# Two feed-forward and two mixer layers in one launch: input loaded in halves, first weight tile on its own, output stored in four parts

## What was changed

X is loaded in two halves, each with its own semaphore; the first tile of W0 is loaded ahead of the scales and the other five tiles. In stage 0 VectorE converts the first tile, then makes XL, then converts the other tiles. GpSimd fills the ring buffer by buffer (gate, up and output weights of one tile, then of the next). In the second layer the sums of squares of the first token half stand between the two halves of the last output products. The output is stored in four parts of two tiles, each when its tiles are scaled, and the last barrier is gone.

```diff
@@ -294,7 +294,9 @@
         def ln_vector(dve, call, xn):
 
             halves = (range(0, TILES // 2), range(TILES // 2, TILES))
-            for half in halves:
+            for n, half in enumerate(halves):
+                if call == 0:
+                    dve.wait_ge(sem(f"x_loaded{n}"), 16)
                 for t in half:
                     vs.step(dve.bn_stats(stats[:, t, :], X[:, t, :]))
                 vs.wait(dve)
@@ -378,8 +380,10 @@
 
                 gs.step(pool.memset(SQA, 0.0))
                 gs.wait(pool)
-            for down in (False, True):
-                for par in range(2):
+            for par in range(2):
+                if stage == 0:
+                    pool.wait_ge(sem("w0_made"), par + 1)
+                for down in (False, True):
                     ffn_ring(pool, par, layer, par, Ticks(pool, c0 + par, [-2]), down)
 
             def body(k):
@@ -432,9 +436,18 @@
                                                start=(k == 0 and part is XH), stop=(k == DK - 1 and part is XL))
                     mm.then_inc(sem(f"gu_ready{n}"), 1)
 
-            def down(c, par, tick):
+            def sums(n):
+                pe.wait_ge(sem(f"sq_added{n}"), c0 - 2 * J0 + J + CREDIT)
+                for t in range(4 * n, 4 * n + 4):
+                    mm = pe.matmul(ps[:, 4, t:t + 1], SQA[:, n, (t % 4) * P:(t % 4 + 1) * P],
+                                   ones[:, 0:1], start=True, stop=True)
+                return mm
+
+            def down(c, par, tick, last=False):
                 pe.wait_ge(sem("ring_down"), tick.at(0))
                 for n in range(2):
+                    if last and n:
+                        sums(0)
                     pe.wait_ge(sem(f"lo_ready{n}"), tick.at(0))
                     for t in range(4 * n, 4 * n + 4):
                         for part in (HH, HL):
@@ -456,15 +469,9 @@
                 body(k)
             gate_up(c0 + J - 1, 1, Ticks(pe, c0 + J - 1, [-1, 0]))
             down(c0 + J - 2, 0, Ticks(pe, c0 + J - 2, [0]))
-            down(c0 + J - 1, 1, Ticks(pe, c0 + J - 1, [0]))
+            down(c0 + J - 1, 1, Ticks(pe, c0 + J - 1, [0]), last=(J == J1))
             if J == J1:
-
-                for n in range(2):
-                    pe.wait_ge(sem(f"sq_added{n}"), c0 - 2 * J0 + J + CREDIT)
-                for t in range(TILES):
-                    mm = pe.matmul(ps[:, 4, t:t + 1], SQA[:, t // 4, (t % 4) * P:(t % 4 + 1) * P],
-                                   ones[:, 0:1], start=True, stop=True)
-                mm.then_inc(sem("ssq_ready"), 1)
+                sums(1).then_inc(sem("ssq_ready"), 1)
 
         def ffn_scalar(act, stage):
             c0, J = J_OF[stage]
@@ -507,13 +514,16 @@
             split = SPLITS[stage]
             ln_vector(dve, stage, XN)
             if stage == 0:
+                dve.wait_ge(sem("w0_first"), 16)
+                dve.tensor_scalar(W0F[:, 0, :], W0[:, 0, :], -ZERO_POINT, None, ALU.add).then_inc(sem("w0_made"), 1)
+            for n in range(2):
+                ln_split_vector(dve, stage, split, n)
+            if stage == 0:
                 dve.wait_ge(sem("w0_loaded"), 48)
-                vs.step(dve.tensor_scalar(W0F, W0[:, :, :], -ZERO_POINT, None, ALU.add))
+                dve.tensor_scalar(W0F[:, 1:J0, :], W0[:, 1:J0, :], -ZERO_POINT, None,
+                                  ALU.add).then_inc(sem("w0_made"), 1)
                 vs.step(dve.tensor_scalar(sD[:, :], sD[:, :], 0.5, None, ALU.mult))
                 vs.wait(dve)
-                dve.sem_inc(sem("w0_made"), 1)
-            for n in range(2):
-                ln_split_vector(dve, stage, split, n)
 
             def tile(c, j, par):
                 t = Ticks(dve, c, [0, -1] + ([-2 * J0 - 1] if layer else [-2]))
@@ -557,8 +567,12 @@
                 vs.step(dve.tensor_scalar(irms[:, :], rstd[:, :], 0.5, None, ALU.mult))
                 vs.wait(dve)
                 for t in range(TILES):
-                    vs.step(dve.scalar_tensor_tensor(X[:, t, :], ps[:, t // 2, (t % 2) * DIM:(t % 2 + 1) * DIM],
-                                                     irms[:, t:t + 1], X[:, t, :], ALU.mult, ALU.add))
+                    ins = dve.scalar_tensor_tensor(X[:, t, :], ps[:, t // 2, (t % 2) * DIM:(t % 2 + 1) * DIM],
+                                                   irms[:, t:t + 1], X[:, t, :], ALU.mult, ALU.add)
+                    if stage == 5:
+                        ins.then_inc(sem("out_ready"), 1)
+                    else:
+                        vs.step(ins)
             vs.wait(dve)
 
         def rms_pool(pool, call):
@@ -1790,9 +1804,13 @@
 
         @block.sync
         def _(sp):
-            sp.dma_start(X[:, :, :], a["x"].rearrange("(t p) d -> p t d", p=P)).then_inc(sem("x_loaded"), 16)
-            sp.dma_start(W0[:, :, :], a["w0"]).then_inc(sem("w0_loaded"), 16)
+            rows = a["x"].rearrange("(t p) d -> p t d", p=P)
+            for n in range(2):
+                half = slice(n * TILES // 2, (n + 1) * TILES // 2)
+                sp.dma_start(X[:, half, :], rows[:, half, :]).then_inc(sem(f"x_loaded{n}"), 16)
+            sp.dma_start(W0[:, 0, :], a["w0"][:, 0, :]).then_inc(sem("w0_first"), 16)
             sp.dma_start(sGU[:, :, :], a["s_gu"]).then_inc(sem("w0_loaded"), 16)
+            sp.dma_start(W0[:, 1:J0, :], a["w0"][:, 1:J0, :]).then_inc(sem("w0_loaded"), 16)
             sp.dma_start(sD[:, :], a["s_down"].unsqueeze(0).broadcast_to([P, DIM])).then_inc(sem("w0_loaded"), 16)
 
             early = J0 * NS // C1
@@ -1823,9 +1841,12 @@
             if stages > 4:
                 mix_sync(sp)
             barrier(sp, 5)
-            barrier(sp, 6)
-            sp.dma_start(a["out"].rearrange("(t p) d -> p t d", p=P), X[:, :, :]).then_inc(sem("out_stored"), 16)
-            sp.wait_ge(sem("out_stored"), 16)
+            rows = a["out"].rearrange("(t p) d -> p t d", p=P)
+            for q in range(4):
+                pair = slice(2 * q, 2 * q + 2)
+                sp.wait_ge(sem("out_ready"), 2 * (q + 1))
+                sp.dma_start(rows[:, pair, :], X[:, pair, :]).then_inc(sem("out_stored"), 16)
+            sp.wait_ge(sem("out_stored"), 16 * 4)
 
         @block.gpsimd
         def _(pool):
@@ -1846,7 +1867,6 @@
             pool.tensor_copy(identb[:, :], ident[:, :])
             pool.drain().then_inc(sem("const_ready"), 1)
             ln_pool(pool, 0)
-            pool.wait_ge(sem("w0_made"), 1)
             ffn_pool(pool, 0)
             barrier(pool, 1)
             pool.memset(BD, 0.0).then_inc(sem("bd_zero"), 1)
@@ -1871,7 +1891,6 @@
                 ln_pool(pool, 5)
                 ffn_pool(pool, 5)
                 rms_pool(pool, 1)
-            barrier(pool, 6)
 
         @block.scalar
         def _(act):
@@ -1893,13 +1912,11 @@
             barrier(act, 5)
             if stages > 5:
                 ffn_scalar(act, 5)
-            barrier(act, 6)
 
         @block.vector
         def _(dve):
             credits(dve, "vector")
             dve.wait_ge(sem("const_ready"), 1)
-            dve.wait_ge(sem("x_loaded"), 16)
             ffn_vector(dve, 0)
             barrier(dve, 1)
             if stages > 1:
@@ -1917,7 +1934,6 @@
             barrier(dve, 5)
             if stages > 5:
                 ffn_vector(dve, 5)
-            barrier(dve, 6)
 
         @block.tensor
         def _(pe):
@@ -1940,7 +1956,6 @@
             barrier(pe, 5)
             if stages > 5:
                 ffn_tensor(pe, 5)
-            barrier(pe, 6)
 
 
 def layouts(i):
```

## The computation

```python
x = x + 0.5 * ffn0(ln(x))       # stage 0, 8-bit weights with a zero point, 704 hidden
x = x + attention(ln(x))        # stage 1
x = x + 0.5 * ffn0(ln(x))       # stage 2
x = x + 0.5 * ffn1(ln(x))       # stage 3, ternary weights, 1024 hidden
x = x + ssd_mixer(ln(x))        # stage 4
x = x + 0.5 * ffn1(ln(x))       # stage 5

def ffn0(x):
    h = silu(x @ ((wq_gate - 128) * s_gate[:, None]).T) * (x @ ((wq_up - 128) * s_up[:, None]).T)
    return h @ ((wq_down - 128) * s_down[:, None]).T

def ffn1(x):
    h = silu(x @ ternary(w_gate).T) * (x @ ternary(w_up).T)
    return (h * rsqrt(mean(h * h) + eps)) @ ternary(w_proj).T
```

## Where the time went without the edit

| what | value |
|---|---|
| time, median of three | 950.01 us (948.43 to 950.02) |
| the profiled execution's own time | 947.57 us |
| its span in the trace | 945.8 us |
| busy share PE, DVE, ACT | 86%, 74%, 67% |
| granted TensorE clock, mean | 0.93 |
| first gate product starts | 18.31 us |
| last scaling of an output tile starts as a group of eight | 937.66 us, takes 3.23 us |
| the store is issued | 940.96 us |

### Its profile

One profiled execution on the slowest core, in us unless ns is written; L12 is line 12 of the kernel. 1 busy time (PEld: TensorE's weight loads), 2 busy tenths in 40 slices (PEclk: granted clock), 3 DMA queues, 4 the chain that ended last, 5 costly groups with the idle time before them and its releaser, 6 DMA issues. The chain is left out here.

```text
span 945.8 us, 18405 instructions
## 1 busy us (share of the span) xinstructions
PE 817.4 (86%) x5355; PEld 678.5 (72%) x5360; DVE 702.6 (74%) x1295; ACT 630.8 (67%) x1082; POOL 292.4 (31%) x292
## 2 busy tenths in 40 slices
PE   4847687858958489999999999999999999998695
PEld 3744475757845478888888888888888888887584
DVE  4997955886465368787888888788787887886744
ACT  2743751746624568788787888868788787885472
POOL 2441001435643212222222222322222222222474
PEclk9988868979977679999999999999999999999798
DMA  6002651000010322222222222222222222210001
GB/s 216 0 3 73 90 71 67 0 1 1 0 45 0 81 68 89 75 87 73 84 88 75 89 78 90 74 81 87 77 87 72 84 86 76 88 62 32 1 0 44
DMA packets 72131, 59.05 MB, mean 62 GB/s; under 512 B 37600, under 2 KB 53728, under 8 KB 71968
## 3 DMA queue, kind: packets, MB, share of 16 engines
q1 hardware_dynamic: 70732, 57.08, 20.5%
q10 hardware_dynamic: 1364, 1.53, 0.6%
HBM read 54.13 MB, written 4.46 MB: 62 GB/s over the span
## 5 line engine op out<-in xcount | busy, mean ns | idle before, releaser
L1699 DVE SCALAR_TENSOR_TENSOR arena<-ps,arena 128x511 f32<-128x511 f32 (+2 forms) x192 | 143.9, 749 | 83.9 <-ACT arena L1510 68.4
L1656 POOL TENSOR_TENSOR arena<-arena 128x512 f32<-128x512 f32 x64 | 81.7, 1276 | 216.5 <-DVE arena L1707 203.8
L1638 POOL TENSOR_TENSOR HL<-arena,HH 128x512 fp32r<-128x512 f32 x64 | 69.9, 1093 | 192.5 <-DVE arena L1707 170.7
L1435 PE MATMUL ps<-arena 128*128 128x256 f32 x512 | 127.4, 391 | 0.6 <-DVE arena L1749 0.6
L1378 PE MATMUL ps<-XH,HH 128*128 128x512 f32 x256 | 114.8, 448 | 3.6 <-POOL HL L1638 3.6
L1516 ACT ACTIVATE arena<-ps 128x512 f32<-128x512 f32 x128 | 76.0, 594 | 54.1 <-PE ps L1399 54.1
L1435 PEld LDWEIGHTS ps<-arena 128*128 128x128 f32 x512 | 91.6, 188 | 22.9 <-DVE arena L1749 6.8
L429 PE MATMUL ps<-XH,ring 128*128 128x512 f32 x224 | 89.9, 401 | 14.5 <-DVE arena L525 10.6
L1378 PE MATMUL ps<-XL,HH 128*128 128x512 f32 x256 | 102.2, 399 | 0.0
L1378 PE MATMUL ps<-XH,HL 128*128 128x512 f32 x256 | 101.8, 398 | 0.0
L1416 PE MATMUL ps<-arena 128*128 128x128 f32 x768 | 96.1, 275 | 1.4 <-DVE arena L1728 1.4
(11 more groups left out here) (219 smaller groups left out, 1806.5 us busy)
## 6 DMA issues: line engine op xcount, KB each, us to landing
arena<-in_w_zx SPq DMA_DIRECT2D x64, 256.0 KB, 2.8
arena<-cs_rows SPq DMA_DIRECT2D x64, 256.0 KB
arena<-in_w_out SPq DMA_DIRECT2D x64, 128.0 KB, 9.1
W<-in_w SPq DMA_DIRECT2D x1, 2304.0 KB, 10.4
arena<-in_w_gu SPq DMA_DIRECT2D x1, 1536.0 KB, 15.4
feature_rows<-arena SPq DMA_DIRECT2D x8, 192.0 KB, 2.6
arena<-feature_rows SPq DMA_DIRECT2D x24, 64.0 KB, 3.1
X<-in_x SPq DMA_DIRECT2D x1, 1024.0 KB, 5.8
```

What stands on the lines that cost most here:

```text
L1435: mm = pe.matmul(ps[:, BO0 + c // 2, (c % 2) * DIM:(c % 2 + 1) * DIM], YG[:, u % 2, c * P:(c + 1) * P], WOS[:, u % 2, :], start=False, sto ...
L1638: pool.tensor_tensor(WL[:, u % 2, :, :], WZX[:, u % 2, :, :], WH[:, u % 2, :, :].bitcast(fp32), ALU.subtract).then_inc(sem("m_wl"), 1)
L1656: pool.tensor_tensor(YA[:, back, :], YA[:, back, :], YQ[:, u % 2, :], ALU.add).then_inc(sem("m_ya"), 1)
L1699: dve.scalar_tensor_tensor(CV[:, u, s:SEQ], ps[:, BX, 0:SEQ - s], CVP[:, ds(t.tile(front, u), 1), TAPS - 1 - s:TAPS - s].squeeze(1), CV[:, ...
```

## Measured

New time over old: 0.9935, so faster.

The changed kernel takes 944.22 us (median of 13 runs, 938.87 to 945.78), the kernel before 950.02 us (13 runs, 945.62 to 953.77). The ratio is 0.9935 with a 95% interval of 0.9918 to 0.9953: by the ratio, 6.2 us faster, between 4.5 and 7.8. The time lies 0.7 us from the forecast of 943.5 us, but the gain does not come from where the forecast had most of it. All ratios here go by the fast runs alone; one of the 23 runs of the kernel before beside experiments 1 to 4 took 4396.57 us and is not among them.

A forecast was written before the change was run, and what follows sets the result against it. The prediction took stage 0 to be bound by VectorE, which simply starts earlier, and savings at the ends to carry over whole: 3.6 + 0.8 + 2.1 = 6.5 us, 950.0 to 943.5 us, range 941.2 to 946.8.

The forecast's parts named there:

- the head: Start of the program: first gate product 4.3 us earlier, ScalarE then held by the ternary weights; 3.6 us gained.
- the sums: Second-layer stage ends: half the sums move into PE's 0.41 us wait, 0.4 us gained in two stages, 0.8 us.
- the store: End of the program: three quarters stored while VectorE still scales, so the last 256 KB land 2.1 us earlier.
- 3 us of transfer: End of the program: of the one store's 4.5 us behind the last scaling, some 3 us are transfer.
- The step that failed: Stage 0 after ScalarE's start: VectorE, busy almost without a gap, bounds it and simply starts earlier, keeping 3.6 us.
- the strongest way to the other side: Start and shifted stages: slower loads leave no gain, TensorE's clock stays low longer; about 951 us, slower given 0.02.
- nothing is altered between the ends: Between the program's ends, apart from second-layer feed-forward stage ends: no change, so savings at an end carry over whole.

The follow-up runs named there:

- experiments 1 to 4: Kernel before with only the new start (0.9996), or only sums and store changed (0.9935); changed kernel with ScalarE's wait moved (0.9868), or twenty zeroing products added (943.27 us).

## Afterwards

### Why the time was right and one term of its sum was wrong

**The total.** Forecast were 943.5 us, measured 944.22 us; the gain forecast was 6.5 us, measured by the ratio 6.2 us (4.5 to 7.8). But the three terms were 3.6 us at the head, 0.8 us from the sums and 2.1 us from the store. The head's term failed, and the sums' was half of what they gave.

**The main cause of the measured gain** is the store in four parts at the end of the program, 2.36 us by the trace, and the sums of squares that moved in between the last output products, 0.8 us in each of two stages. With these alone on the kernel before, and the head as before, the ratio was 0.9935 (0.9910 to 0.9961), the same as for the whole change. With the head's part alone (X in halves, the first weight tile ahead) it was 0.9996 (0.9969 to 1.0022).

**The store: right.** The forecast was 2.1 us, since three quarters of the output would be stored while VectorE still scales. The span ended 4.91 us after the last scaling before and 2.55 us after it with four parts: 2.36 us. A store of 256 KB lands 2.2 us after its issue (median of the four), where 1 MB took 4.5 us: 2.3 us for three quarters of the bytes, by estimate 3.1 us for all of them, as the forecast's 3 us of transfer had it. The barrier that went with the change can have cost 0.07 us at most, the time between the last scaling and the store's issue before. The Trainium skill (DMA: Bandwidth & Descriptors, Anatomy of one DMA — SWDGE (gpsimd) path) fits a DMA issued on GpSimd's path by about 2.0 us fixed plus the bytes at 436 GB/s, which gives an estimate of 2.6 us for 256 KB and of 4.4 for 1 MB; these stores are issued on SyncE's queue, and their measured 2.2 and 4.5 us lie near it and decide.

**The sums: right mechanism, half the size.** The forecast was that 0.96 us of the sums would move into a gap of 0.41 us and delay the products by 0.55, for 0.4 us a stage. Measured from the start of the last tile's first HL remainder to the reading of the sums it was 5.69 us before and 4.88 after, 0.8 us, in the last stage; in the other second-layer stage it was 5.98 and 4.88, but 5.68 in a trace without the moved sums, so 0.8 to 1.1 us there. The first half's sums took 1.05 us and the products behind them started 0.37 us later than before (1.97 us after the last tile's first output product, for 1.60), not 0.55. Behind the products the remaining eight records took 0.95 us and not 1.92, and started about 0.2 us sooner after the first of these products (1.03 us, for 1.23), which the forecast didn't count: 0.97 + 0.20 - 0.37 = 0.8 us.

**The head: wrong step.** Two things were forecast rightly: the first gate product near 14 us (13.52, from 18.31), and that ScalarE would then be held by the ternary weights, at about 18.4 us (19.36). The step that failed was that these remaining 3.6 us would carry through the rest of the stage because VectorE bounds it. The forecast named a slower load of the ternary weights and a clock that stays low for longer as the strongest way to the other side, but its sum had nothing for either, and both came. The lead shrank like this:

- 4.79 us at the first gate product.
- 2.76 us at ScalarE's first table load. It waits for a load of 1.5 MB that it does not need yet, because the wait stands ahead of the loop and not ahead of the copy that reads the weights. The forecast set this at 3.6; it took the load's issue at about 3 us, but with two more loads ahead of it the issue moved from 3.10 to 3.82 us, and it landed 15.2 us later.
- TensorE, done with its first tile at 17.5 us, is idle for 4.89 us, and the granted clock falls to 1.2 GHz while it is. The second tile's gate and up products then run at the low level (granted clock 0.57 from 22 to 28 us; before, 1.00). VectorE, which bounds the loop, is idle for 1.38 us before that tile's second half, and by the third tile the lead is 0.82 us (its multiplication starts at 36.86 us, from 37.68).
- From there to the next stage's start it takes 33.17 us, and 32.10 before, so that stage starts at 70.03 us, from 69.78. The last output products run half at the low level (from 61.3 us), where before they all ran at full clock. This last loss isn't shown to be the change's: all six traces with the new head have 33.2 us here, but a trace with the old head and only the two ends changed has 33.54.
- Averaged over four traces with the new head and two with the old, the lead is 2.6 us at VectorE's first multiplication, 1.2 at the third tile's, and 0.8 at the end of the stage (69.28 us, from 70.05).

**What shows it.** With that one wait moved behind each tile's SiLUs, ahead of the copy that reads the ternary weights, TensorE was idle for 1.41 us and kept its full clock, stage 0 ended at 64.91 us, and the kernel took 937.52 us (ratio 0.9868, 0.9829 to 0.9907). With the wait kept and TensorE's idle time filled with twenty products that write zeros, the clock stayed full as well (one trace). From VectorE's first multiplication to that of the third tile it then took 13.30 us, as with the wait moved and as before the change, and 15.24 us in the changed kernel. So of the 5.1 us between 70.03 and 64.91 about 3.2 are the wait's (VectorE's first multiplication at 21.62 us, for 18.37) and 1.9 the clock's; in the three other traces with the wait and the low clock the clock's part is 1.1 to 1.4 us. The Trainium skill (Advanced Engine Details and Errata, Clock Domains) has the TensorE array's clock gated to 1.2 GHz when it is idle; by that rule filling the idle time should keep 2.4 GHz, and the trace agrees: 1.00 for 0.57.

**Why the total came out all the same.** Read stage by stage the change gives about 0.8 us in stage 0 (by the averages above), 0.8 us twice from the sums and 2.4 us from the store: 4.8 us. That lies inside the measured interval, near its lower end, and at the middle of what a repeat gave (ratio 0.9948, 0.9914 to 0.9981: 4.9 us, 1.8 to 8.2). The other 1.4 us of the 6.2 are not traced to a part of the change. A head that was overrated by 2.8 us, sums that were underrated by 0.8, and this remainder made the sum look exact: that it came within 0.3 us of the measured gain was luck.

**What stays open.** Stage 1 took 83.0 to 88.8 us in eight traces with the same code. The traces with an early end of stage 0 have the long ones, and whether the one brings the other on, or both were draws, was not settled. Stage 4, also the same in all, took 599.45 us in the one trace of the kernel before and 596.1 to 597.1 in the seven others. Of the 8.7 us between the traces before and after (945.8 and 937.1 us), 5.2 lie in stages 1, 2 and 4 and are no gain that the change is shown to make; the timed runs say 6.2. The forecast had it that nothing is altered between the ends, while GpSimd's new order in filling the ring holds in every feed-forward stage; in the stage 2 of both traces VectorE reaches the last tile at the same time within 0.05 us (46.42 us into it, from 46.47), so no gain of this order shows. The range of the forecast, 941.2 to 946.8 us, held the median, but single executions of the changed kernel went from 938.45 to 949.63 us.

### What to carry to other kernels

When a load is moved earlier, look for the next wait on the path that the profile could not show, since it had long been met: here a wait on other weights that stood ahead of a loop and not at their first use. A stretch "bound by VectorE" need not pass a lead on when the engine that feeds it is made to idle: TensorE, idle for 4.9 us here, came back at half its clock. And a total that agrees with its forecast is no proof of the terms: one part at a time, on the kernel before, told them apart here.

### What the runs showed of the hardware

The low level of the clock moved when the work was shifted: before, it fell on the first tile's products (0.55 from 20 to 22 us), after on the second's (0.50 from 22 to 26 us). With the wait moved, or with the idle time filled, it was gone: the granted clock is 1.00 in every stretch from 10 to 50 us. The idle time ahead of it explains the second tile's low level, as the filler products show. It is not shown to explain the others: in stage 1 the clock is low with TensorE at work, and no run tried why. That stage is the larger surprise. Its first 45 us have a granted clock of 0.84 in all eight traces, but from 60 to 75 us into it the granted clock is 0.90 in the changed kernel's first trace and 0.61 in its second, and the stage takes 83.0 and 88.8 us. The table by stretches, the first trace (busy us of PE alone, granted clock, DMA share, GB/s) and then the second (busy us of PE, PEld, DVE, ACT and POOL ahead of the clock):

```profile
130.03:145.03 15.00, 12.55 (x224) 0.90 0.25 30
```

```profile
129.36:144.36 15.00, 13.60 (x227) 11.62 (x226) 6.02 (x9) 8.40 (x19) 0.00 (x0) 0.61 0.31 36
```

That is 5.8 us between executions of one program, as much as the whole change, so one run of each kernel could have shown either sign.
